# First unit's decays through memory in pairs of levels, gate rows stored behind the loop, write strengths behind the segment sums

**Profiler page.** The page is one execution under the profiler, slowest core; times in us unless marked ns, Lnnn a source line. Parts: engine busy times, 40 slices in busy tenths (PEclk is TensorE's granted clock), DMA queues, the critical chain, the costliest instruction groups (busy, mean ns, idle before and its releaser), DMA issues. The chain is left out here.

```text
span 1074.9 us, 55579 instructions
## 1 busy us (share of the span) xinstructions
PE 965.5 (90%) x21864; PEld 610.2 (57%) x21864; DVE 808.1 (75%) x2136; ACT 633.7 (59%) x1944; POOL 333.1 (31%) x369
## 2 busy tenths in 40 slices
PE   6850479999999999999999999999999874999997
PEld 4520246666666666666666666666666553544446
DVE  4720468898998888899898899988888735577672
ACT  2530257777777777777777776777777550432230
POOL 2010024444543444354344445334444501000000
PEclk9775689999999999999999999999999885999999
DMA  5155344444333444433443443334443230055551
GB/s 170 23 71 69 50 156 116 123 126 122 117 103 118 118 127 127 120 111 105 119 120 122 132 123 103 112 115 123 129 128 107 88 103 20 19 196 190 189 172 40
DMA packets 100657, 121.57 MB, mean 113 GB/s; under 512 B 28528, under 2 KB 60656, under 8 KB 100496
## 3 DMA queue, kind: packets, MB, share of 16 engines
q1 hardware_dynamic: 100624, 121.10, 38.6%
HBM read 113.59 MB, written 5.38 MB: 111 GB/s over the span
## 5 line engine op out<-in xcount | busy, mean ns | idle before, releaser
L527 POOL TENSOR_TENSOR KQ<-dec,Q 128x256 f32<-128x256 f32 x256 | 221.9, 882 | 518.1 <-ACT Q L647 212.1
L1234 PE MATMUL pX<-hT,wh 128*128 (+1 forms) x512 | 251.8, 615 | 1.0 <-DVE Vr L926 1.0
L976 DVE TENSOR_TENSOR KQ<-dec,K 128x512 f32<-128x512 f32 (+1 forms) x256 | 180.9, 717 | 7.7 <-DMA dec<-lev 3.8
L1234 PEld LDWEIGHTS pX<-hT,wh 128*128 128x128 f32 x512 | 90.1, 196 | 71.9 <-issue 71.8
L705 ACT COPY M<-pM 128x128 f32<-128x128 f32 x128 | 34.1, 266 | 155.4 <-PE pM L1367 155.2
L926 DVE SCALAR_TENSOR_TENSOR Kr<-pX,cw,Kr 128x510 f32<-128x510 f32 (+2 forms) x96 | 71.0, 739 | 54.0 <-ACT Kr L621 52.7
L1386 PE MATMUL pM<-M,XT 32*32 32x32 f32 x4096 | 58.3, 194 | 50.6 <-ACT M L705 50.6
L1367 PEld LDWEIGHTS pM<-X,A 32*32 32x32 f32 x4096 | 44.3, 107 | 77.8 <-issue 74.0
L1386 PEld LDWEIGHTS pM<-M,XT 32*32 32x32 f32 x4096 | 44.1, 107 | 61.6 <-issue 56.2
L926 DVE SCALAR_TENSOR_TENSOR Vr<-pX,cw,Vr 128x510 f32<-128x510 f32 (+2 forms) x96 | 71.2, 741 | 3.8 <-ACT Vr L633 0.5
L926 DVE SCALAR_TENSOR_TENSOR Qr<-pX,cw,Qr 128x510 f32<-128x510 f32 (+2 forms) x96 | 70.7, 737 | 3.8
(11 more groups left out here) (228 smaller groups left out, 2003.3 us busy)
## 6 DMA issues: line engine op xcount, KB each, us to landing
dec<-decay_dram SPq DMA_DIRECT2D x248, 256.0 KB
wh<-Wh_dram SPq DMA_DIRECT2D x128, 128.0 KB, 4.0
cwb<-route_dram SPq DMA_DIRECT2D x32, 512.0 KB, 4.0
wo<-Wo_dram SPq DMA_DIRECT2D x32, 128.0 KB
w<-w_dram SPq DMA_DIRECT2D x64, 64.0 KB, 2.0
dec<-lev SPq DMA_DIRECT2D x8, 256.0 KB
decay_dram<-lev SPq DMA_DIRECT2D x2, 1024.0 KB, 29.5
decay_dram<-lev SPq DMA_DIRECT2D x1, 2048.0 KB, 14.4
```

Source lines behind the costliest of these rows:

```text
L527: pool.tensor_tensor(later(KQ[:, lv, 1, :], s), later(dec[:, lv, :], s), later(Q[:, :], s), ALU.mult).then_inc(s_qscaled, 1)
L976: dve.tensor_tensor(to, f, of, ALU.mult).then_inc(s_scaled, 1)
L1234: last = pe.matmul(ps, wh[:, w, c, :], columns_of(u, c), start=c == 0, stop=c == DC - 1)
```

**Timings so far.**

| what | value |
|---|---|
| median of 3 runs | 1079.29 us (1075.99 to 1081.34) |
| the profiled execution's own time | 1076.83 us |
| its span | 1074.9 us |
| TensorE matmul busy | 965.5 us (90%) |
| VectorE, ScalarE, GpSimd busy | 808.1, 633.7, 333.1 us |

**Task.**

```python
mod = (silu(c) @ wmod).reshape(4, 6, 1, 256)      # sa, ca, ga, sb, cb, gb
h = layernorm(x) * (1 + ca) + sa
q, k, v = (silu(short_conv(h @ W)) for W in (Wq, Wk, Wv))       # 16 heads x 128
g = -exp(A_log) * softplus(h @ Wf1 @ Wf2 + dt_bias)             # log decays, 8 groups per head
beta = sigmoid(h @ Wb)                                          # write strengths
# per token: S *= exp(g); S += k (beta (v - k S)); o = q S
x = x + ga * (rms(o * silu(h @ Wg + bg)) * norm_w) @ Wo         # ga: a "gate row"
h = layernorm(x) * (1 + cb) + sb
x = x + gb * (shared_mlp(h) + top8_of_32_experts(h))
```

**Patch.** Unit 0's decays are stored to `decay_dram` in four transfers of two levels each, and loaded from there as those of the other units are; the gate rows are stored behind SyncE's loop; the matmuls of the write strengths stand behind the segment sums of the first half, and ScalarE's exponential of them behind the first half's tables. One bank of the tables' ring changes, since the write strengths' bank is no longer free in between.

```diff
--- before.py
+++ after.py
@@ -293,7 +293,7 @@
 
                 return 3 * b_ + 2 * blk
 
-            TABLES = ((pM2, (pW[:, 0:HALF], pW[:, HALF:], pM1, pM3)), (pM3, (pA, pM3)))
+            TABLES = ((pM2, (pW[:, 0:HALF], pW[:, HALF:], pM2, pM3)), (pM3, (pA, pM3)))
 
             def pipeline(eng, first, body, last):
 
@@ -432,20 +432,25 @@
                     load_wo(first)
                     load_wk(at(None, 1), ahead=True)
                     load_wq(at(None, 1), ahead=True)
-                    for lv in range(LEVELS):
-                        sp.wait_ge(s_lev, 4 if lv < 4 else 8)
-                        rows = lev[0:NG, lv, 0:TU].unsqueeze(1).to_broadcast([NG, GC, TU])
-                        sp.dma_start(dec[:, lv, :], rows).then_inc(s_dec[lv], 16)
-                    for k in range(2):
-                        sp.dma_start(decay_dram[0:P, 4 * k:4 * k + 4, :], lev[:, 4 * k:4 * k + 4, 0:TU])\
-                          .then_inc(s_stored[k], 16)
-                    sp.wait_ge(s_mod, 2)
-                    for k, r in enumerate((4, 10)):
-                        for c in range(DC):
-                            sp.dma_start(gate_dram[k, :, c * P:(c + 1) * P].rearrange("b p -> p b"), modT[:, r + c, :],
-                                         allow_slow_non_contiguous=True).then_inc(s_gates, 16)
-                    for k in range(2):
-                        sp.wait_ge(s_stored[k], 16)
+                    def store_levels(k):
+                        sp.dma_start(decay_dram[0:P, 2 * k:2 * k + 2, :], lev[:, 2 * k:2 * k + 2, 0:TU])\
+                          .then_inc(s_stored[k % 2], 16)
+
+                    def load_levels(k):
+                        sp.wait_ge(s_stored[k % 2], 16 * (k // 2 + 1))
+                        for lv in (2 * k, 2 * k + 1):
+                            load_decay(first, lv)
+
+                    sp.wait_ge(s_lev, 4)
+                    store_levels(0)
+                    store_levels(1)
+                    load_levels(0)
+                    sp.wait_ge(s_lev, 8)
+                    store_levels(2)
+                    load_levels(1)
+                    store_levels(3)
+                    load_levels(2)
+                    load_levels(3)
 
                     def body(c, b, a, n, late=False):
 
@@ -480,7 +485,7 @@
                         if late:
                             sp.wait_ge(s_lev, 2 * LEVELS)
                             sp.dma_start(decay_dram[P:2 * P, :, :], lev[:, :, TU:]).then_inc(s_stored[0], 16)
-                            sp.wait_ge(s_stored[0], 32)
+                            sp.wait_ge(s_stored[0], 48)
 
                     def units(i):
 
@@ -495,6 +500,11 @@
                     for t, n in ((gw[:, :, :], "gate_w"), (fc1[:, :, :], "fc1"), (up[:, :, :], "up"),
                                  (down[:, :, :], "down")):
                         sp.dma_start(t, d[n].rearrange("(c p) n -> p c n", p=P)).then_inc(s_fw, 16)
+                    sp.wait_ge(s_mod, 2)
+                    for k, r in enumerate((4, 10)):
+                        for c in range(DC):
+                            sp.dma_start(gate_dram[k, :, c * P:(c + 1) * P].rearrange("b p -> p b"), modT[:, r + c, :],
+                                         allow_slow_non_contiguous=True).then_inc(s_gates, 16)
                     sp.wait_ge(s_gates, 64)
                     sp.dma_start(gates[:, :, :, :].rearrange("p k b n -> p (k b n)"),
                                  gate_dram.rearrange("k b n -> (k b n)").unsqueeze(0).to_broadcast([P, 2 * B * D]))\
@@ -595,10 +605,6 @@
                     act.activation(nega[:, :], alog[:, :], ACT.Exp).then_inc(s_exp1, 1)
                     act.wait_ge(s_exp1, 7)
                     act.mul(nega[:, :], nega[:, :], -1.0).then_inc(s_exp1, 1)
-                    act.wait_ge(s_gp, 5)
-                    act.activation(beta.rearrange("p f h n -> p f n h"),
-                                   pM1[:, 0:NB * H].rearrange("p (f n h) -> p f n h", f=2, n=NU),
-                                   ACT.Exp, scale=-1.0).then_inc(s_exp1, 1)
 
                     def level_tables(hf, banks):
 
@@ -672,6 +678,10 @@
                         tap_k(a, ahead=True)
                         tap_q(a, ahead=True)
                         level_tables(0, TABLES[0])
+                        act.wait_ge(s_gp, 5)
+                        act.activation(beta.rearrange("p f h n -> p f n h"),
+                                       pM1[:, 0:NB * H].rearrange("p (f n h) -> p f n h", f=2, n=NU),
+                                       ACT.Exp, scale=-1.0).then_inc(s_exp1, 1)
                         silu_k(a)
                         square_k(a)
                         silu_q(a)
@@ -1539,6 +1549,10 @@
                     decay_logits(1, pA)
                     pe.wait_ge(s_modb, 16)
                     modulation(range(4, 12), pM3)
+                    pe.wait_ge(s_set, 1)
+                    pe.wait_ge(s_sums, 16)
+                    pe.wait_ge(s_modc, 2)
+                    level_sums(0, *TABLES[0])
                     pe.wait_ge(s_wb, 48)
                     for f in range(2):
                         for slot in range(NU):
@@ -1549,11 +1563,6 @@
                                     last = pe.matmul(pM1[lane(p), to:to + H], hT[:, c, t0:t0 + 64], wb[:, c, :],
                                                      start=c == 0, stop=c == DC - 1)
                     last.then_inc(s_gp, 1)
-                    pe.wait_ge(s_set, 1)
-                    pe.wait_ge(s_sums, 16)
-                    pe.wait_ge(s_exp1, 9)
-                    pe.wait_ge(s_modc, 2)
-                    level_sums(0, *TABLES[0])
                     for i in range(-3, 0):
                         if i == -1:
                             level_sums(1, *TABLES[1])
```

**Forecast.** SyncE's chain of transfers at the start was taken to bound the kernel where the change acts. Resuming at 76 instead of 119 gains 43 us, less 1 at the end: 1037 us, range 1029 to 1047.

**Effect.** Faster: a run takes 3.6% less time than it did.

The changed kernel took 1039.14 us (median; 1038.74 to 1039.6), the kernel before 1078.14 us on the same chip: a ratio of 0.9636, 95% interval 0.9609 to 0.9663, so 39.0 us or 3.6% faster. The profiled execution's span is 1036.9 us against 1074.9.

The account below looks back on a forecast made before the run.

Parts of the forecast that it names:

- The chain of SyncE at the start bounds the stretch: Start: SyncE's queued transfers delay the load of unit 1's taps; ScalarE waits 48.47 us and goes on at 119.33.
- The loads out of the table are what is slow: Start: unit 0's eight decay loads from the level table, begun at 43.46 us, take 28.84 us to issue.
- The gate rows only follow in the chain, 16.79 us of issue: Start: four gate stores stand behind the decay loads, ahead of unit 1's taps; the change takes them off.
- 4 MB at the rate of the later store take about 29 us, so the last decays come at about 70: Start: a later 2 MB store lands in 14.4 us; at that rate 4 MB from about 41 end near 70.
- The case feared: Start: 4 MB at 256 KB per 5.2 us take 83 us from 41; gate rows 11 us late, about 1099 us.
- Late write strengths push VectorE, and compute sets the resumption (ScalarE's first tap of unit 1) at about 76: Start: the exponential moves from 34.46 to about 47, VectorE's later work comes some 5 us later, ScalarE free at about 76.
- The gate rows fit at the end, with little to spare; 1 us off: End: 34 us of room for 17 of issue, a few of landing and an 8.6 us load; 1 us off the gain.

**Why the prediction was right.**

The main cause: before the change, ScalarE stood still for 48.47 us in front of unit 1's first tap (its first multiplication by the short convolution's weights `cw`), because SyncE could issue the load of those taps only at 110.97 us; after it, the load is issued at 57.99 and the tap is taken at 76.82 instead of 119.33. The time fell from 1078.14 to 1039.14 us, 39.0 us, which is this gain of 42.5 less 3.5, a difference of the size seen between executions of one kernel (1031.32 to 1039.6 for the changed one).

- *The chain of SyncE at the start bounds the stretch.* Right. With unit 0's decays through memory alone, and nothing else changed, the first tap came at 77.24 us and the kernel took 0.9646 of its time before.
- *The loads out of the table are what is slow.* Right, but half the story. Each brought 256 KB in 5.2 us, 50 GB/s (262,144 bytes by 5.2 us). Reading rows 0, 18, ... 126 in place of 0 to 7 brought that to 1.9 us a load, with the same bytes and order, and the kernel to 1044.93 us against 1074.47: eight adjacent rows were the limit. The Trainium skill, page SBUF — State Buffer, section Door 1: The DMA port swizzle, has it that bandwidth goes by the ports which the partitions reach, about 27 GB/s each; its table puts rows 0 to 7 on two ports, which gives an estimate of 54 GB/s, and the trace agrees with its 50. For the spread rows, on eight ports by that table, the page's figure would be 218 GB/s; the 1.9 us measured are 138, so no run here shows that figure, and what held the loads at 138 is open.
- *The gate rows only follow in the chain, 16.79 us of issue.* The prediction took them off the chain without a price. They were the second hold: with the four gate stores alone moved behind the loop, the first tap came at 94.44 us, 24.9 sooner, and the kernel took 0.9832 of its time. It was more than their issue: SyncE waited for the 2 MB of decay stores issued ahead of them, and these had landed by 91.90 us without the gate rows and by 110.49 with them; the load of the taps behind them then took 8.36 us with the gate rows and 2.05 without. The two gains do not add (42.1 with the decays alone, 24.9 with the gate rows alone, 49.0 with both and the write strengths left where they were), because behind both the compute chain of the start is the floor: at 70.30 us the first tap waited for no transfer. With the decays through memory, the gate rows in their old place still held the tap until 77.24.
- *4 MB at the rate of the later store take about 29 us, so the last decays come at about 70.* The estimate was too long: 4 MB moved from 40.14 to GpSimd's last scaling at 62.70, 22.6 us, about 186 GB/s. It cost the forecast nothing, since compute ended later. The case feared, 4 MB at the pace of the old loads in 83 us, did not come.
- *Late write strengths push VectorE, and compute sets the resumption (ScalarE's first tap of unit 1) at about 76.* Right: 76.82, with VectorE waiting 7.97 us for the write strengths and TensorE 7.03 us for VectorE. With the write strengths put back the tap came at 70.30, and side by side the kernel took 1024.71 us against 1036.56 for the whole change. The segment sums do come 3 us sooner (first store of decays at 40.14 against 42.90 without the move), but the transfers had time to spare by then, so the sooner tables bought nothing; VectorE's second softplus (the decays of the second half of the tokens) started at 46.43 instead of 41.94 and took 1.55 us longer.
- *The gate rows fit at the end, with little to spare; 1 us off.* They fit easily, and nothing shows the 1 us. At the end their issue took 4.20 us, not 16.79, they had landed 14.5 us after the first was issued, and the gate load then had 24.2 us until its reader, against 8.6 us for its landing before. The reader waited for no transfer.

Of the 42.5 us at the tap the profiled span shows 38.0. From the first tap to the reader of the gate rows the kernel before took 781.24 us and the changed one 783.89, from there to the end 174.33 and 176.19: together the missing 4.5. A second execution of the same changed kernel had a span of 1029.3 us, 7.6 less, and took 778.45 and 174.99 for the same two stretches, so the 4.5 are within what executions differ by, and nothing is shown to have changed in steady state. Most of the 7.6 lies where the last units drain: the stretch from 787 us to the reader took 73.7 us at a granted clock of 0.83 in the one and 67.3 at 0.92 in the other. The 32 routing matmuls behind it took 6.88 us in the one and 3.80 in the other. That the total came within 2.1 us of the forecast is thus in part luck; the 42.5 at the tap against 43 forecast is not.

**What to carry to other kernels.**

When everything waits for one queue at the start, list all that stands on that queue and price each by what lands late because of it, not by its own issue time: here 8 KB of gate rows, stored element by element, held back 2 MB. Once the transfers are off the critical path, look at the compute chain before making the transfers start sooner still: the move that brought the tables 3 us earlier delayed the resumption by 6.

A copy of a few table rows to many partitions is cheap or dear by which rows it reads. Here reading them back from memory, or spreading them over the partitions, both avoided the slow case.

**What the runs showed of the hardware.**

**Small elements hold up large transfers that were issued ahead of them.** The median time to landing of the two 1 MB decay stores was 29.5 us with the four gate stores queued behind them and 16.5 without. In the window from 88 to 93 us the queue's engines were busy for 0.65 of the time at 13 GB/s with them, and for 0.34 at 130 GB/s without. By what a later transfer delays an earlier one's completion was not tried.

**VectorE's steps grew while GpSimd worked.** Nine steps of the second softplus took 6.50 us before, when GpSimd stood still beside them, and 8.05 us in the changed kernel, where three scalings of GpSimd fell into their time and took 1.04, 1.37 and 0.73 us, 3.14 together. Six of the nine steps took 0.69 us, as all nine did before; the three that began while a scaling ran took 1.19 to 1.22. In the second execution the nine took 8.35 us, again with GpSimd at work beside them. The Trainium skill, page SBUF — State Buffer, section Who interferes with whom, says that the two share a port pair under an exclusive lock. The trace agrees in that both were slowed: VectorE lost 1.55 us, half of what GpSimd worked, and two of the scalings took 1.04 and 1.37 us, where one with VectorE idle, at 62.70 us, took 0.73. That it is a lock, no run here shows.

**TensorE's clock rose at the routing matmuls in one execution and not in another.** Windows over the routing matmuls (us, busy of each engine, granted clock, DMA share, GB/s), first the changed kernel's first profile, then its second:

```profile
871.00:874.70 3.70, 3.43 (x16) 3.46 (x17) 3.29 (x10) 1.02 (x2) 0.00 (x0) 0.50 0.02 4
874.70:881.40 6.70, 6.70 (x34) 6.70 (x33) 1.00 (x2) 2.30 (x3) 0.00 (x0) 0.50 0.00 0
```

```profile
864.60:868.30 3.70, 3.42 (x16) 3.46 (x17) 3.30 (x10) 1.02 (x2) 0.00 (x0) 0.50 0.02 4
868.30:872.10 3.80, 3.80 (x35) 3.80 (x34) 0.99 (x2) 2.30 (x3) 0.00 (x0) 0.95 0.00 0
```

The granted clock stayed at 0.50 of full speed, the 1.2 GHz level, through the window in the one and was at 0.95, nearly all of it at 2.4 GHz, in the other. TensorE had been idle for 11.88 us in the one, 12.40 in the other, and had then transposed 16 blocks in both; in the kernel before, 11.89 us of idleness were followed by the rise (0.93), so these two lengths alone do not tell the cases apart. So 3 us of the span came or went with the clock, in the same program.
